# Moving a subtraction to GpSimd and reordering VectorE in a two-layer graph kernel

### Which function is being tuned?

```python
h = jnp.maximum(_layernorm(x, axis=-1), 0.0)         # x: (8, 1024, 256) f32
x = x + _L0_gnn_ref(h, adj, L0_gnn_W, L0_gnn_b)      # adj: (1024, 1024) of 0 and 1, int32
h = jnp.maximum(_layernorm(x, axis=-1), 0.0)
x = x + _L1_gnn_ref(h, adj, L1_gnn_W, L1_gnn_a)

def _L0_gnn_ref(x, adj, W, b):                       # W: (256, 512)
    mi = jnp.einsum('bkd,od->bko', x, W[:, :Din])
    mj = jnp.einsum('bkd,od->bko', x, W[:, Din:])
    deg = a.sum(axis=1)
    return deg[None, :, None] * (mi + b) + jnp.einsum('ij,bjo->bio', a, mj)

def _L1_gnn_ref(X, A, W, a):                         # W: (256, 128), a: (2, 128, 1)
    h = jnp.einsum('bnf,fo->bno', X, W)
    e = einsum(h, a[0]) + swapaxes(einsum(h, a[1]), 1, 2)
    e = jax.nn.leaky_relu(e, 0.2) + -1e9 * (1.0 - adj)
    alpha = jax.nn.softmax(e, axis=-1)
    return jnp.concatenate([jnp.einsum('bij,bjo->bio', alpha, h), h], axis=-1)
```

### Which lines change?

GpSimd subtracts the mean of x tiles 4 to 7 (before: VectorE), each pair ahead of the inverse deviations of that pair, with a semaphore of its own on which the transposes wait. In VectorE's program the statistics of tiles 4 and 5 stand ahead of `mj_rest(0)` and `lo1(3)`, those of tiles 6 and 7 ahead of `mj_rest(1)` and `lo1(4)`. The attention weight sums, with the copy of the weights, move from between `mj_rest(4)` and `mj_rest(6)` into the first two rounds of the neighbour loop. ScalarE makes the masks of tiles 0 and 1 in rounds 4 and 5 (before: 0, 1 and 2 in rounds 4, 6 and 7), and GpSimd makes the mask of tile 2 in round 7.

```diff
--- before.py
+++ after.py
@@ -20,10 +20,11 @@
 ROW_BUFFERS = 4
 COUNTED = 2
 ROWS_IN = (6, 7, 4, 3, 0, 5, 1, 2)
-ACT_MASKS = {4: 0, 6: 1, 7: 2}
-POOL_MASKS = {1: 4, 2: 6, 3: 7, 4: 5}
+ACT_MASKS = {4: 0, 5: 1}
+POOL_MASKS = {1: 4, 2: 6, 3: 7, 4: 5, 7: 2}
 DVE_MASKS = {3: 3}
 X_LOADS = [(0, 1), (2, 3), (4, 5, 6, 7)]
+POOL_CENTERS = (4, 5, 6, 7)
 PAIRS = 4
 T1_GROUPS = [(0,), (1,), (2,), (3,), (4, 5), (6, 7)]
 STORES = [(0, 1), (2, 3), (4, 5), (6,), (7,)]
@@ -144,6 +145,7 @@
         shifted = [sem(f"shifted{n}") for n in "12"]
         rstd_ready = [sem(f"rstd{n}_ready") for n in "12"]
         xn_ready = [sem(f"xn{n}_ready") for n in "12"]
+        xn1_pool = sem("xn1_pool")
         t_done = [sem(f"t{n}_done") for n in "12"]
         h_hi_ready = sem("h_hi_ready")
         h_lo_ready = sem("h_lo_ready")
@@ -231,7 +233,15 @@
                     pool.sem_inc(pool_passed)
                 pool.tensor_tensor(mi_b[:, t, :], mi_b[:, t, :], b_bc, ALU.add).then_inc(mi_b_ready, 1)
 
+            def center1(t):
+                pool.wait_ge(moments_ready[0], t + 1)
+                pool.sem_inc(pool_passed)
+                pool.tensor_scalar(xn[:, t, :], xs[:, t, :], moments[:, 0, t, 0:1], None,
+                                   ALU.subtract).then_inc(xn1_pool, 1)
+
             for n in range(PAIRS):
+                for t in POOL_CENTERS[2 * n - 4:2 * n - 2] if n >= 2 else ():
+                    center1(t)
                 norm1_scale(n)
             for t in range(T):
                 add_bias(t)
@@ -444,35 +454,27 @@
             stats1((3,))
             center1(3)
             lo1(2)
+            dve.wait_ge(x_loaded[2], 16)
+            stats1((4, 5))
             mj_rest(0)
             lo1(3)
-            dve.wait_ge(x_loaded[2], 16)
-            stats1((4, 5))
-            center1(4)
-            center1(5)
+            stats1((6, 7))
             mj_rest(1)
             lo1(4)
-            stats1((6, 7))
-            center1(6)
-            center1(7)
             mj_rest(2)
             mj_rest(3)
             lo1(5)
-            dve.wait_ge(small_loaded, 16)
-            dve.tensor_copy(wa[:, :, 0:H], w_att)
+            for t in range(4, T):
+                mj_rest(t)
 
             def attention_sums(k):
+                if k == 0:
+                    dve.wait_ge(small_loaded, 16)
+                    dve.tensor_copy(wa[:, :, 0:H], w_att)
                 for c in range(2):
                     ins = dve.tensor_tensor_reduce(wa_products[:, 2 * k + c, :], w_att[:, k, :], a_bc[:, c, :], 1.0,
                                                    0.0, ALU.mult, ALU.add, wa[:, k, H + c:H + c + 1])
                 ins.then_inc(wa_sums, 1)
-
-            mj_rest(4)
-            attention_sums(0)
-            mj_rest(5)
-            attention_sums(1)
-            mj_rest(6)
-            mj_rest(7)
 
             def first_layer(t):
 
@@ -517,6 +519,8 @@
                 if t + COUNTED >= COUNTED_FROM:
                     add_mi(t + COUNTED)
                 center2(t)
+                if t < K:
+                    attention_sums(t)
                 if t in DVE_MASKS:
                     make_mask(DVE_MASKS[t])
             for t in range(COUNTED_FROM, T):
@@ -616,7 +620,10 @@
                 if n >= 4:
                     pe.wait_ge(h_lo_ready, n - 3)
                 for q, t in enumerate(T1_GROUPS[n]):
-                    pe.wait_ge(xn_ready[0], t + 1)
+                    if t in POOL_CENTERS:
+                        pe.wait_ge(xn1_pool, POOL_CENTERS.index(t) + 1)
+                    else:
+                        pe.wait_ge(xn_ready[0], t + 1)
                     for k in range(K):
                         ins = nc.tensor.transpose(t1_result(n)[:, k, P * q:P * q + P], xn[:, t, P * k:P * k + P], ident[:])
                 ins.then_inc(t_done[0], 1)
```

### Where does the old version spend its time?

The page is one execution under the profiler, slowest core; times in us unless marked ns, Lnnn a source line. Parts: engine busy times, 40 slices in busy tenths (PEclk is TensorE's granted clock), DMA queues, the critical chain, the costliest instruction groups (busy, mean ns, idle before and its releaser), DMA issues.

```text
span 75.7 us, 1393 instructions; the slowest of 8 cores (74.8 to 75.7 us)
## 1 busy us (share of the span) xinstructions
PE 66.2 (87%) x465; PEld 56.0 (74%) x465; DVE 52.6 (70%) x136; ACT 49.1 (65%) x88; POOL 25.1 (33%) x50
## 2 busy tenths in 40 slices
PE   3994499695999999999999975978999999999960
PEld 1341478364789899999999953436989999999950
DVE  1093686959479599899898603389689999994410
ACT  3332427282999932999918594899999898963000
POOL 1024013315988224999934299300000000000000
PEclk9999999999999999999999999999999999999999
DMA  1899999999999999998100000000000030210431
GB/s 11 288 121 263 300 300 284 329 340 314 329 335 346 340 335 323 327 277 312 50 9 0 0 4 0 0 0 0 0 0 0 9 139 0 79 60 0 142 109 35
DMA packets 4183, 11.56 MB, mean 153 GB/s; under 512 B 464, under 2 KB 976, under 8 KB 4176
## 3 DMA queue, kind: packets, MB, share of 16 engines
q1 hardware_dynamic: 4032, 11.41, 48.1%
q10 hardware_dynamic: 144, 0.07, 0.3%
HBM read 10.42 MB, written 1.05 MB: 151 GB/s over the span
## 4 chain that ended last, share of the span: by engine, by line
PE 56%; ACT 17%; DVE 9%; DMA 8%; issue 6%; SPq 1%; DVEq 0%; ACTq 0%
PE single L754 17%; PE single L663 10%; PE single L664 9%; PE pair L602 9%; DMA wl_raw<-in_front 8%; ACT adj_t_raw L327 4%; PE pair L597 4%; ACT adj_t_raw L370 3%; ACT hT_hi L272 2%; ACT hh L318 2%; DVE stats L393 2%; PE pair L621 2%; PE single L634 2%; DVE hT_lo L414 1%; ACT mj_hi L279 1%
## 5 line engine op out<-in xcount | busy, mean ns | idle before, releaser
L663 PE MATMUL single<-mj_hi,adjT 128*128 128x258 f32 (+1 forms) x64 | 16.2, 292 | 0.1
L754 PE MATMUL single<-hh,adj_t_raw 128*128 128x128 f32 x128 | 15.7, 276 | 0.1
L664 PE MATMUL single<-mj_lo,adjT 128*128 128x256 f32 x64 | 15.6, 281 | 0.0
L754 PEld LDWEIGHTS single<-hh,adj_t_raw 128*128 128x128 f32 x128 | 14.9, 192 | 0.3 <-DVE adj_t_raw L559 0.3
L538 DVE CUSTOM_DVE_ANT_0 adj_t_raw<-adj_t_raw,mask_raw 128x1024 f32<-128x1024 f32 (+1 forms) x9 | 9.9, 1101 | 4.1 <-ACT adj_t_raw L327 4.0
L663 PEld LDWEIGHTS single<-mj_hi,adjT 128*128 128x128 f32 x64 | 12.1, 189 | 0.4 <-DVE mj_lo L425 0.3
L664 PEld LDWEIGHTS single<-mj_lo,adjT 128*128 128x128 f32 x64 | 12.1, 188 | 0.0
L216 POOL TENSOR_SCALAR rstd<-moments 128x1 f32<-128x1 f32 (+1 forms) x12 | 3.4, 281 | 20.8 <-DVE moments L397 20.6
L602 PE MATMUL pair<-ident,adj_t_raw 128*128 128x128 f32 x64 | 8.7, 276 | 0.8 <-ACT adj_t_raw L367 0.4
L327 ACT ACTIVATE adj_t_raw<-n_bc,hh 128x1024 f32<-128x1024 f32 (+1 forms) x9 | 9.0, 1015 | 0.4 <-PE n_bc L686 0.4
L370 ACT ACTIVATE adj_t_raw<-adj_t_raw,neg_max 128x1024 f32<-128x1024 f32 x7 | 8.0, 1145 | 1.4 <-DVE neg_max L538 1.4
(11 more groups left out here) (68 smaller groups left out, 106.0 us busy)
## 6 DMA issues: line engine op xcount, KB each, us to landing
adj_t_raw<-in_adj_t SPq DMA_DIRECT2D x8, 512.0 KB, 13.4
mask_raw<-in_adj SPq DMA_DIRECT2D x8, 512.0 KB, 18.8
out<-xs SPq DMA_DIRECT2D x3, 256.0 KB, 2.4
xs<-in_front SPq DMA_DIRECT2D x2, 256.0 KB, 5.2
wl_raw<-in_front SPq DMA_DIRECT2D x2, 256.0 KB, 4.7
xs<-in_front SPq DMA_DIRECT2D x1, 512.0 KB, 8.0
small<-in_front SPq DMA_DIRECT2D x1, 384.0 KB, 8.5
out<-xs SPq DMA_DIRECT2D x1, 128.0 KB, 2.0
```

The lines of the kernel that those rows point to most:

```text
L663: nc.tensor.matmul(bank[:, 0:width], w, mj_hi[:, j, 0:width], start=j == 0, stop=False)
L664: ins = nc.tensor.matmul(bank[:, 0:D], w, mj_lo[:, j, :], start=False, stop=j == T - 1)
L754: ins = nc.tensor.matmul(o_bank[t % O_BANKS][:, 0:H], pT[t % 2][:, j, :], hh[:, j, 0:H], start=j == 0, stop=j == T - 1)
```

### How long did it take before?

| what | before |
|---|---|
| time, median of 3 (lowest to highest) | 77.39 us (77.23 to 77.46) |
| profiled execution: its time | 77.64 us |
| profiled execution: span of the slowest core | 75.7 us (cores: 74.8 to 75.7) |
| busy TensorE matmul | 66.2 us, 87% |
| busy VectorE | 52.6 us, 70% |
| busy ScalarE | 49.1 us, 65% |
| busy GpSimd | 25.1 us, 33% |
| granted TensorE clock, slowest core | 1.000 |

### What was expected?

TensorE was taken to wait in the first layer's transform for x normalized by in-order VectorE. Front -2.0, loop +0.5, tail -0.5 sum to -2.0 us: 75.4 us, range 74.7 to 76.5.

### Did it help?

Faster: a run takes 1.1% less time than it did.

| | before | after |
|---|---|---|
| time, median | 77.58 us | 76.61 us |
| ratio to before, 95% interval | | 0.9891 (0.9869 to 0.9912) |
| profiled execution: its time | 77.64 us | 77.06 us |
| profiled execution: span of the slowest core | 75.7 us | 74.9 us |
| spans of the eight cores | 74.8 to 75.7 us | 72.9 to 74.9 us |

A forecast was written before the change was run, and what follows sets the result against it.

The forecast's parts named there:

- the front's gain: First layer's transform, ahead of the neighbour sums: transposes come earlier, so the neighbour sums begin about 2 us earlier.
- The other two terms: Neighbour loop: 0.3 to 0.8 us lost to the weight sums; tail: some 0.5 us back from the moved mask.
- The mechanism in the front: First layer's transform: statistics of tiles 4 and 5 start at about 11.8 us; TensorE then runs gapless into the neighbour sums.
- 0.5 to 0.75 us a tile: First layer norm: length of GpSimd's mean subtraction, estimated from its 128x256 addition at 0.73 us; two tiles done by 13.7 to 14.1.
- The loss in the loop: Neighbour loop: the 2.2 us weight sums enter where VectorE was busy 14.64 of 17.10 us; 0.3 to 0.8 us lost.
- The tail: Last rectified tiles: the 1.05 us ScalarE mask delayed them; on GpSimd it stands in nobody's way, some 0.5 us back.
- The strongest rival: Front and loop: GpSimd subtractions take 1.3 us each, tiles 4 and 5 come 0.5 us later, 78.9 us; slower 0.04.

### Why was the prediction right in direction and wrong in size?

**Main cause of the outcome.** The kernel got faster (76.61 against 77.58 us) because GpSimd's subtractions and the earlier statistics bring the neighbour sums forward: they start 13.95 us after the first real matmul of the transform, before 14.69. It got only half as much faster as forecast because in the shifted loop GpSimd's masks collide with VectorE's additions and subtractions on some cores (an addition or subtraction that starts while a mask runs ends only after it, up to 1.30 us in place of 0.42), and the slowest core sets the time. With these masks left out of the changed kernel it took 75.65 us, 0.96 us less; with the same masks one round later, all work kept, 75.99 us, 0.62 us less. The kernel before without these masks took 77.64 us, no less than with them. The collisions are thus a cost of the change.

**The steps that failed.** The forecast added up 2.0 us won in the front (the stretch ahead of the neighbour sums), 0.5 us lost in the loop and 0.5 us won at the tail. Two steps of it failed: the front's gain was mis-sized, 0.74 us in place of 2.0, and the collisions of GpSimd's masks with VectorE in the loop, 0.6 to 1.0 us, had no term. The other two terms were off in the kernel's favour. On a core without a collision that delayed it (core 1) the parts were 0.74 us in the front, 0.3 us won and not lost up to the transposes of tile 6, and 0.8 us at the tail, 1.8 us from the first real matmul to the end. That this lies near the forecast 2.0 is luck: errors cancelled.

**The mechanism in the front was right in the main.** The prediction said that the statistics of tiles 4 and 5 start at 11.8 us and that the transposes need not wait any more for VectorE. They started at 11.69. It also said that TensorE then runs without a gap into the neighbour sums; it still waited 0.41 and 0.30 us, now for GpSimd.

**The size of the front was wrong.** The step in it that failed is "0.5 to 0.75 us a tile" for GpSimd's subtraction, read from its addition of two arrays (0.73 us). One took 0.93 us, and four of them with the inverse deviations between are one chain. With an operation of two constants in its place, which took 0.405 us, the neighbour sums started 1.2 us earlier still, at 12.7 us, and the front gave the 2 us that were forecast. That length lies below the forecast range. An estimate by adding up the same chain (start at 12.72 us, 1.07 us of inverse deviations between the pairs): at 0.6 us a tile TensorE would have had no gap and the front would have given the 2 us, at 0.75 us a tile 1.4 us. The Trainium skill ("GPSIMD Engine Reference", section "Engine selection") calls a one-input operation on GpSimd "roughly line-rate"; the form with constants agrees (0.405 against 0.35 us for VectorE's subtraction), the subtraction of a per-row operand does not (0.93).

**The loss in the loop was forecast for the wrong reason.** The prediction said that the weight sums, 2.2 us, enter a loop in which VectorE has little room, and cost 0.3 to 0.8 us. In the loop they took 1.0 us, since in the front they had run beside GpSimd's additions, and on cores without a collision no time was lost: 0.74 us gained at the start of the loop, 1.0 us at the transposes of tile 6. With the sums put back the kernel took 76.48 us, which the intervals do not tell from 76.61. My own first explanation, that the sums had eaten the slack which would hide the collisions, fell with that run: the collisions stayed.

**What took time in the loop instead.** GpSimd wants adjacency row tile 4 in the second round of the loop. The loop is earlier now, the load is not (landed 29.3 to 30.3 us after the start of the core's span before, 29.7 to 31.5 us after): before, one of the eight cores had to wait for it (0.45 us), with the change all eight (0.19 to 1.53 us). On the two cores that waited longest, 1.25 and 1.53 us, the masks of this and the next round fell on VectorE's addition (0.75 and 0.91 us, undisturbed 0.42) and subtraction (1.15, undisturbed 0.35), and the second-layer transposes of tile 6 came 0.7 to 1.2 us later than on the others. With GpSimd's masks one round later nobody waited for a row, no subtraction took over 0.56 us, and the kernel took 0.9781 of the time before (0.9755 to 0.9808), against 0.9891 (0.9869 to 0.9912) with the change as it was. It is thus shown that the place of these masks against VectorE decides what the collisions cost. That the load sets this place is read from the traces of the eight cores; no run moved the load alone. Why some cores wait up to 1.3 us longer for it than others was not tried.

**The tail was undersized, and did not add up.** The prediction gave 0.5 us for the mask that ScalarE no longer makes before the last tiles. On undisturbed cores it was worth 0.8 us; with the masks put back the kernel took 76.82 us, only 0.2 more and not clear of noise. In its trace the cores that are late by a collision had to wait in that place anyway.

**The strongest rival** was GpSimd at 1.3 us for a subtraction beside a busy VectorE, with 78.9 us. It pointed at the right operation; 0.93 us was the length. The four took 0.925 to 0.933 us whatever ran beside them on VectorE, so nothing points to a busy VectorE as the reason.

**A page on the collision.** The Trainium skill ("SBUF — State Buffer", section "Who interferes with whom") says that VectorE and GpSimd share a port pair as an exclusive lock, taken by a VectorE instruction with two SBUF inputs or in a two-port mode, and that the one that comes second waits for the whole instruction. The traces agree for the addition of two SBUF arrays: begun during a mask it ended 0.27 us after the mask, begun before one it kept its 0.42 to 0.43 us. The subtraction has one input and was drawn out too, which fits the page if it runs in a two-port mode; no row here names its mode. The statistics (0.43 us, one input) never were in 102 meetings, nor was the sum with one operand in PSUM (0.48 us) in three.

### What carries over to other kernels?

Price an operation by a row of the same form on the same engine: an addition of two arrays (0.73 us) did not give the price of GpSimd's subtraction of one number per row (0.93), and an operation with constants (0.405) would not have either. When a stage is moved forward, list what in it waits for a load: the load stays where it was, and an engine off the critical path that now waits for it starts at another moment and can hold up the one that is on it. In a kernel of many cores read all of them, from a common event: the time follows the core on which a late first load and a bad meeting of the two engines add up to most, and gains on the others do not show. Check each term of a sum against its own part of the trace, for a total can come out near by errors that cancel.

### What did the runs show of the hardware?

- GpSimd's 128x256 operation on one f32 array took 0.405 us as multiply and add with two constants, and 0.930 us as the subtraction of a per-row operand.
- VectorE's addition of two SBUF arrays, 0.42 us alone, took up to 1.30 us where a 1.05 us GpSimd mask had begun just before it; its subtraction, 0.35 us alone, up to 1.15 us. Begun while a mask ran, every addition ended 0.27 us after the mask and every subtraction 0.14 to 0.17 us after it. Without these masks all additions took 0.42 to 0.43 us.
- VectorE's statistics (0.43 us, one input) kept their length beside the same masks.
- The products of the weight sums took 0.28 to 0.29 us in the loop and up to 0.82 us beside GpSimd's additions.
